# An even plan of fillers for eight pipelined cross attentions, wide weight loads outside the steps, and query stacks placed by TensorE

## The chip, the cores and the metric

The kernel runs as one program on all 8 cores of one Trainium2 chip. Cores 0 to 3 share one die, cores 4 to 7 the other. Each core has TensorE (PE in the rows, its weight loads PEld), VectorE (DVE), ScalarE (ACT), GpSimd (POOL) and SyncE (SP), which here issues the DMAs. The metric is the device time in microseconds of the slowest core.

Each core computes the first layers for all 8 sequences ("slots"), and the last layers for its own sequence alone. The cores exchange nothing.

## The reference, cut to what matters

A decoder of four layers, each with an attention or a scan, a cross attention and a feed-forward part. The change touches the first cross attention, called l0x, and the loads of the weights of the feed-forward part behind it, l0f:

```python
x = x + _L0_xattn_ref(_layernorm(x), ctx_1024, Wq, Wkv, Wout)   # x (8, 56, 128), ctx_1024 (8, 1500, 128)
# in _L0_xattn_ref: 8 heads of 16
q  = (x @ Wq.T).reshape(B, T, H, D)
kv = (xmel @ Wkv.T).reshape(B, S, 2, H, D)
q, k, v = _rope(q, arange(T)) * scale, _rope(kv[:, :, 0], arange(S)) * scale, kv[:, :, 1]
attn = softmax(einsum('bthd,bshd->bhts', q, k), axis=-1)
out  = einsum('bhts,bshd->bthd', attn, v).reshape(B, T, C) @ Wout.T
x = x + _L0_ffn_ref(_layernorm(x), ...)                         # a small attention, then 8 experts, W1 and W2
```

## The kernel before

**Arithmetic.** Queries, keys and context are held as a high and a low fp16 half, and a product is the sum of three fp16 products. For the scores the three products stand on top of each other in the partitions: a "stack" has 3 x 32 rows, and row 96 carries minus the row maximum, so that one matmul with 97 rows gives the shifted scores.

**Work of l0x.** The 8 slots go through a pipeline of steps b = -1 to 8 (`steps0`). In step b the core does, for slot b, 12 score units (`score_unit`: four fp16 matmuls, 97 x 125 weights, 112 columns), 12 exponentials on ScalarE (L965), and 12 units of weights times values (`pv_unit`: eight fp32 matmuls, 125 x 17 weights, 56 columns; a trace counts each of them as two, hence x16); for slot b+1 the 12 row maxima (`max_unit`: one matmul of 500 columns and a reduction on VectorE, L1021), from which VectorE makes a diagonal (`DG`, L1043), TensorE a row (`SH`) and ScalarE a copy into row 96 (L960), which the scores of slot b+1 wait for. Slots b+1 and later are prepared by short items, the fillers:

- `T` (slot b+3): ScalarE makes the high half of a third of the context (L685), GpSimd the low half (L711). It needs the context load of the slot (`load_ctxt`, semaphore `ctxt_in`).
- `K`, `R` (b+3): three matmuls of 500 columns each for a third of the keys and of the rotated keys; VectorE multiplies them with the rope tables (L704), GpSimd adds them (L714).
- `H` (b+3): ScalarE (L693) and GpSimd (L717) split the keys into halves. SyncE then writes them to DRAM (`keep_keys`, L734) and reads them back as stacks (`stack_keys`, L783).
- `V` (b+1): twelve matmuls for a third of the values, copied by ScalarE (L689).
- `G`, `N`: twelve fp32 matmuls of ctx with itself for slots 2, 3 and 4 (`load_ctx`, L728) and a copy; a later layer uses them.
- `F` (b-1): the division by the row sums.

**Order.** Nothing is scheduled by a tool. `X0_PLAN` gives the fillers of 13 places in a step, `X0_HEAD` those of step -1, `X0_MAXIMA` and `HEAD_MAXIMA` the number of maxima at each place, `X0_BANKS` the PSUM banks; `ACT_LATE` and `DVE_LATE` move an item to a later place on that engine alone. Each engine walks through the same table in order and waits on semaphores, so an item that is not ready holds up all that stands behind it on its engine. In every place the fillers `T` and `SH` stand ahead of the exponential on ScalarE, the others behind it.

**Queries.** All queries are rotated at once (slots 0 and 1 first, `rotate(0, 2)`). Slots 0 and 1 are placed into stacks by 16 small matmuls with selection weights. Slots 2 to 7 go to DRAM (L811) and come back in six DMAs a slot (`stack_queries`, L805).

**DMA.** SyncE's queue is in order too. In a step b it has `load_ctxt(b+4)`, `keep_keys(b+3)`, the queries and keys of b+3, and in steps 0, 1, 6 and 8 a wide load of weights for l0f (`WIDE_LOADS`).

## Time and profile before

| | |
|---|---|
| median of 3 runs | 641.81 us (640.86 to 642.43) |
| the profiled execution | 644.69 us, span of the slowest core (1) 642.9 us |
| spans of the cores | 623.6 to 642.9 us |
| PE busy | 560.9 us (87%), 5983 matmuls |
| DVE, ACT, POOL busy | 346.0, 333.1, 206.8 us |
| DMA | 52.97 MB, mean 82 GB/s |
| l0x on core 1 | from 108.6 us to about 295 us of the span |

All rows below are from core 1, whose span is the longest. "Idle before <- X" is the time in which an engine stood still, and what ended it. In the table of windows, PEclk is the granted TensorE clock as a share of 2.4 GHz: 1.00 is the level of 2.4, 0.50 that of 1.2 GHz. A step of l0x shows in the trace as the stretch between the first scores of two slots: these start at 147.55 us (slot 0), 170.0, 188.9, 209.9, 228.8, 247.7, 264.9 and 281.2 us (slot 7).

### The profile page before, as it was taken

The page shows a single profiled execution, that of the slowest core. Times are in us where ns is not written, and L with a number is a line of the kernel's source. Part 1 is how long each engine was busy: PE and PEld are TensorE (multiplying, and loading weights), DVE is VectorE, ACT ScalarE, POOL GpSimd, SP SyncE. Part 2 cuts the span into 40 slices and gives each one's busy share as a digit, 9 for nine tenths or more (in the row PEclk, how much of TensorE's full clock was granted, in tenths as well). Part 3 has the DMA queues.
Part 4 walks back from the last instruction along what each step waited for, and adds up shares of the span by engine and source line. Part 5 has one row for each costly group of instructions (what it writes and reads, how often), then busy time and mean ns, then how long its engine had stood idle before and what let it go on. Part 6 is the DMA issues. An engine that isn't in the chain of part 4 may idle for free.

```text
span 642.9 us, 14147 instructions; the slowest of 8 cores (623.6 to 642.9 us)
## 1 busy us (share of the span) xinstructions
PE 560.9 (87%) x5983; PEld 367.0 (57%) x5983; DVE 346.0 (54%) x672; ACT 333.1 (52%) x630; POOL 206.8 (32%) x168
## 2 busy tenths in 40 slices
PE   4979888578999999999979888997779889999897
PEld 2335665334666567677447554444657677566566
DVE  1488432176666775612477623664564563653563
ACT  2122444024645655564967625996437465277373
POOL 1593322053644557800209990000035710000000
PEclk8587789775999999999999876999899998899998
DMA  8610145515488653851000010001711615200000
GB/s 259 208 45 2 49 88 155 93 49 141 139 240 256 168 139 126 203 160 55 8 2 3 1 34 0 2 2 47 313 49 49 80 21 71 30 2 2 2 2 3
DMA packets 14244, 52.97 MB, mean 82 GB/s; under 512 B 4444, under 2 KB 4700, under 8 KB 12902
## 3 DMA queue, kind: packets, MB, share of 16 engines
q1 hardware_dynamic: 14182, 52.07, 30.3%
q8 instruction: 47, 0.77, 0.5%
q14 instruction: 15, 0.12, 0.1%
HBM read 44.18 MB, written 7.89 MB: 81 GB/s over the span
## 4 chain that ended last, share of the span: by engine, by line
PE 50%; DVE 24%; ACT 9%; DMA 7%; issue 5%; POOL 5%; SPq 0%; DVEq 0%; ACTq 0%; POOLq 0%
PE PS L256 49%; DMA R<-ctx 5%; DVE MX L1021 4%; DVE KS L704 2%; DVE MX L2156 2%; POOL WB L1123 2%; DMA W<-small 2%; POOL WB L1124 2%; ACT R L1374 1%; ACT R L1382 1%; DVE PX L534 1%; ACT RS L320 1%; DVE DG L1043 1%; ACT KS L1180 1%; DVE Z L555 1%
## 5 line engine op out<-in xcount | busy, mean ns | idle before, releaser
L1021 DVE TENSOR_REDUCE MX<-PS 128x1 f32<-128x500 f32 x96 | 60.3, 673 | 31.7 <-PE PS L256 31.2
L256 PE MATMUL PS<-IDH 128*128 128x256 f16 x504 | 69.6, 282 | 0.0
L256 PEld LDWEIGHTS PS<-IDH 128*128 128x128 f16 x504 | 50.1, 104 | 12.0 <-issue 3.0
L714 POOL TENSOR_TENSOR KS<-KS 128x500 f32<-128x500 f32 x24 | 29.8, 1240 | 81.1 <-DVE KS L704 81.1
L256 PEld LDWEIGHTS PS<-QS,KS 97*125 97x125 f16 (+1 forms) x480 | 45.3, 144 | 14.5 <-issue 3.5
L256 PE MATMUL PS<-QS,KS 97*125 97x112 f16 (+1 forms) x480 | 49.7, 228 | 0.7 <-ACT QS L960 0.7
L256 PE MATMUL PS<-KS,QS 96*128 96x500 f16 (+1 forms) x120 | 46.2, 416 | 4.5 <-DVE MX L1021 2.1
L256 PE MATMUL PS<-QS,WB 128*128 128x448 f16 (+1 forms) x240 | 46.4, 311 | 0.0
L1861 POOL TENSOR_SCALAR WB<-WB 128x512 f32<-128x512 f32 x8 | 12.6, 1579 | 101.5 <-ACT DG L1849 80.4
L256 PE MATMUL PS<-KS 56*64 56x56 f32 (+3 forms) x616 | 31.4, 237 | 9.5 <-DVE KS L1695 2.3
L256 PE MATMUL PS<-R 125*128 125x128 f32 (+2 forms) x202 | 32.6, 313 | 7.4 <-DMA R<-ctx 7.1
L256 PEld LDWEIGHTS PS<-KS 64*64 64x64 f32 (+3 forms) x616 | 28.9, 150 | 16.7 <-ACT KS L1405 5.0
L704 DVE TENSOR_TENSOR KS<-PS,KS 128x500 f32<-128x500 f32 x48 | 30.4, 669 | 13.7 <-PE PS L256 13.6
L256 PEld LDWEIGHTS PS<-R 125*128 125x128 f32 (+2 forms) x202 | 28.9, 218 | 13.3 <-issue 12.0
L256 PEld LDWEIGHTS PS<-QS,WB 128*128 128x128 f16 (+1 forms) x240 | 22.9, 116 | 20.5 <-issue 9.3
L2156 DVE TENSOR_REDUCE MX<-PS 128x1 f32<-128x500 f32 x48 | 30.3, 673 | 7.8 <-PE PS L256 7.6
L1123 POOL TENSOR_SCALAR WB<-WB 128x512 f32<-128x512 f32 x16 | 24.9, 1558 | 27.0 <-ACT WB L1116 27.0
L256 PE MATMUL PS<-R,WSO 128*128 128x500 f16 x126 | 33.2, 393 | 0.2 <-DVE R L1561 0.2
L693 ACT ACTIVATE R<-KS 128x500 f16<-128x500 f32 x24 | 14.9, 620 | 33.8 <-POOL KS L714 33.8
L717 POOL TENSOR_TENSOR R<-KS,R 128x500 f16<-128x500 f32 x24 | 27.1, 1139 | 9.3 <-ACT R L693 8.8
L1202 DVE TENSOR_TENSOR KS<-KS 128x448 f16<-128x448 f32 x32 | 19.4, 623 | 18.4 <-ACT KS L1180 18.4
L312 ACT ACTIVATE SQ<-PS 128x224 f32<-128x224 f32 (+1 forms) x27 | 8.6, 321 | 35.7 <-PE PS L256 35.5
(374 smaller groups left out, 1196.7 us busy)
## 6 DMA issues: line engine op xcount, KB each, us to landing
KS<-k_halves SPq DMA_DIRECT2D x26, 375.0 KB, 6.8
k_halves<-R SPq DMA_DIRECT2D x10, 750.0 KB, 3.9
R<-ctxt SPq DMA_DIRECT2D x9, 750.0 KB, 13.1
R<-ctx SPq DMA_DIRECT2D x8, 750.0 KB
WB<-big SPq DMA_DIRECT2D x4, 1024.0 KB, 13.7
WB<-big SPq DMA_DIRECT2D x2, 1536.0 KB, 9.9
W<-small SPq DMA_DIRECT2D x1, 2280.5 KB, 11.7
WB<-k_halves SPq DMA_DIRECT2D x6, 375.0 KB, 5.5
```

Of the source, the lines that this page charges most:

```text
L256: return PE.matmul(out_, l, r, start=start, stop=stop, skip_group_check=skip)
L312: A.activation(part(name, SQ, h), centred(name, h), ACT.Square).then_inc(sem("square_ready"), 1)
L693: A.activation(KHL[:, 0, cut], KT[:, c, 0, :], ACT.Copy).then_inc(sem("k_high"), 1)
L704: V.tensor_tensor(KT[:, c, r, :], PS[:, n, 0:500], ROPE_K[:, r * SK + c * 500:r * SK + (c + 1) * 500], ALU.mult).then_inc(sem("k_free"), 1)
L714: G.tensor_tensor(KT[:, c, 0, :], KT[:, c, 0, :], KT[:, c, 1, :], ALU.add).then_inc(sem("k_whole"), 1)
L717: G.tensor_tensor(KHL[:, 1, cut], KT[:, c, 0, :], KHL[:, 0, cut], ALU.subtract).then_inc(sem("k_split"), 1)
L1021: V.tensor_reduce(MX[:, u1, c:c + 1], PS[:, MAX_BANKS[c % len(MAX_BANKS)], 0:500], AX.X, ALU.max).then_inc(sem("m_done"), 1)
L1123: link(pool, "pool_chain", G.tensor_scalar(raw, raw, SPLIT_GAIN, None, ALU.mult))
L1124: G.tensor_tensor(halves[:, 1], raw, halves[:, 0], ALU.subtract).then_inc(sem("proj_split"), 1)
L1202: V.tensor_tensor(HH[:, m % 4, 1, :], HW[:, m % 4, :], HH[:, m % 4, 0, :], ALU.subtract).then_inc(sem("l0f_low"), 1)
L1861: link(pool, "pool_chain", G.tensor_scalar(raw, raw, SPLIT_GAIN, None, ALU.mult))
L2156: V.tensor_reduce(MX[:, o, c:c + 1], PS[:, OWN_MAX_BANKS[c % 3], 0:500], AX.X, ALU.max).then_inc(sem("own_max"), 1)
```

## The change

1. **New tables.** `X0_PLAN`, `X0_HEAD` and the counts of maxima are written anew: the keys stand in the first places of a step, the values in the middle, and there is a maximum in nearly every place up to the tenth. A new filler `U` is `T` for slot b+4, at places 9 to 11; it takes the place of `T` in the plan. `SH` stands at the last place, and the scores of the next step wait for it at their first unit.
2. **Order on TensorE.** In a place the first maximum now comes ahead of the scores, and the value products are done in pairs at every second place.
3. **Query stacks.** A new filler `P` (`place_queries`) makes the stack of slot b+2 with 16 matmuls of 56 columns in steps 0 to 5, and ScalarE copies it. The way through DRAM is gone, with its 37 DMAs.
4. **The Gram matmuls `G` of slot 2** go from ahead of and behind the placing of slots 0 and 1 to the tenth place of step -1; ten matmuls on `IDH` whose result nobody reads (`keep_clock`) stand where they were. In SyncE's queue `load_ctx(2)` goes behind `stack_keys(1)`.
5. **Wide loads.** 1.5 MB (`proj_in`) in step 4 instead of 0; what was loaded in steps 1 and 6 is one load of 4 MB issued when l0x has ended.

```diff
@@ -87,18 +87,18 @@
...
 STACK0, SHIFTROW = 3 * R0, 96
-X0_PLAN = "G0|G1 T0|G2 T1|G3 T2|N0||K0 R0|DG0 K1|R1 SH0 V0|K2 R2 H0|V1 H1|V2 F0 H2|"
-X0_HEAD = "T0 T1 T2|N0||K0 R0|H0|K1 R1|H1|K2 R2|Q0|DG0|SH0|Q1|H2"
-HEAD_MAXIMA = (0, 2, 2, 2, 1, 1, 1, 1, 2, 0, 0, 0, 0)
-ACT_LATE, DVE_LATE = {"V": 1, "H": 1, "R": 1}, {"F": 1, "T": 1}
+X0_PLAN = "K0|R0|K1|R1|K2 H0|R2|V0 H1|V1|V2 H2|F0 U0|DG0 P0 G0 G1 U1|G2 G3 U2|SH0 N0"
+X0_HEAD = "T0 T1 T2|||K0|R0|K1|R1 H0|K2|R2 H1|Q0|G0 G1 G2 G3|DG0 N0|SH0 H2|Q1 U0 U1 U2"
+HEAD_MAXIMA = (0, 2, 2, 1, 1, 1, 1, 1, 1, 2, 0, 0, 0, 0)
+ACT_LATE, DVE_LATE = {"V": 1, "H": 1}, {"F": 3}
 MAX_BANKS, SCORE_BANKS = (0, 5), (3, 4)
-X0_MAXIMA = (2, 2, 2, 1, 2, 2, 1, 0, 0, 0, 0, 0, 0)
+X0_MAXIMA = (1, 1, 1, 2, 1, 1, 1, 2, 1, 1, 0, 0, 0)
 LAG = 2
...
@@ -786,30 +786,17 @@
         WIDE_LOADS = {
-            0: (0, BAT["wo"], 0, "proj_in"),
-            1: (BAT["w1"], THIRD_CTXT, BAT["w1"], "big0_in"),
-            6: (THIRD_CTXT, NBIG, THIRD_CTXT, "big0_in"),
+            4: (0, BAT["wo"], 0, "proj_in"),
             8: (BAT["wo"], BAT["w1"], 0, "big0_in"),
+            9: (BAT["w1"], NBIG, BAT["w1"], "big0_in"),
         }
...
         def x0_sp(sp):
-            def stack_queries(slot):
-                for h in range(2):
-                    for n in range(3):
-                        r0 = R0 * n + HD0 * h
-                        src = qscr[:, Q_HALF[n], slot * S:(slot + 1) * S].rearrange(
-                            "(g h p) t -> h p g t", h=2, p=HD0)[h]
-                        sp.dma_start(qs0(slot)[r0:r0 + HD0, :, h, 0:S], src).then_inc(sem(f"q_in{slot % 2}"), 16)
             def step(b, has_d, has_c, has_b):
...
                     load_ctxt(sp, 3)
-                    sp.wait_ge(sem("x0_split"), 4)
-                    sp.dma_start(qscr[:, :, 2 * S:T], QH[:, :, 2 * S:T]).then_inc(sem("scratch_out"), 16)
-                    sp.wait_ge(sem("scratch_out"), 16 * 2)
                 if has_b:
...
@@ -817,7 +804,6 @@
...
                     need(sp, "m_ready", 12 if b < 0 else 0)
-                    stack_queries(b + 3)
                     stack_keys(sp, b + 3)
...
@@ -825,13 +811,24 @@
...
                     load_late(sp, b)
-                if b in WIDE_LOADS:
+                if b in WIDE_LOADS and b <= B:
                     load_wide(sp, b)
...
         QUERY_ROWS = w("query_rows").bitcast(f16)
+        def place_queries(n, first, end):
+            count = (end - first) * S
+            for g in range(G0):
+                for h in range(2):
+                    at_, rows_ = (g * 2 + h) * count, (g * 2 + h) * 96
+                    for x, (r0, r1) in enumerate(((0, 64), (64, 96))):
+                        last = mm(PS[r0:r1, n + at_ // T, at_ % T:at_ % T + count], QUERY_ROWS[:, rows_ + r0:rows_ + r1],
+                                  QH[:, x, first * S:end * S])
+            return last
         def x0_pe(pe):
...
@@ -840,25 +837,24 @@
...
             read = {0: ("x0_split", 2), 1: ("q_stacked", 2), 2: ("q_stacked", 2), 5: ("x0_split", 1), 7: ("g_copied", 2)}
-            for c in (0, 1):
-                prep_pe(pe, "G", 2, c, 7, read)
+            keep_clock(5, 6)
             pe.wait_ge(sem("rest_in"), 16)
             pe.wait_ge(sem("x0_split"), 2)
-            for g in range(G0):
-                for h in range(2):
-                    at_, rows_ = (g % 2 * 2 + h) * 2 * S, (g * 2 + h) * 96
-                    for x, (r0, r1) in enumerate(((0, 64), (64, 96))):
-                        last = mm(PS[r0:r1, 1 + g // 2, at_:at_ + 2 * S], QUERY_ROWS[:, rows_ + r0:rows_ + r1],
-                                  QH[:, x, 0:2 * S])
+            last = place_queries(1, 0, 2)
             last.then_inc(sem("x0_ends"), 1)
-            for c in (2, 3):
-                prep_pe(pe, "G", 2, c, 7, read)
+            keep_clock(5, 4)
             def step(b, has_d, has_c, has_b):
...
                     n = bank0(kind, c)
+                    if kind == "P":
+                        need(pe, *read[n])
+                        pe.wait_ge(sem("x0_split"), 4)
+                        place_queries(n, b + 2, b + 3).then_inc(sem("q_placed"), 1)
+                        read[n] = "q_stacked", b + 3
+                        return
                     if kind not in ("SH", "F"):
...
@@ -880,6 +876,10 @@
                 def score_unit(m):
+                    if m == 0:
+                        pe.wait_ge(sem("sh_copied"), b + 1)
+                    if m == 0 and b == 0:
+                        pe.wait_ge(sem("x0_split"), 3)
                     need(pe, "e_ready", b * KJ + m + 1 - len(SCORE_BANKS))
...
@@ -902,10 +902,7 @@
...
                     if c == 0:
-                        if b + 1 < 2:
-                            pe.wait_ge(sem("q_stacked"), b + 2)
-                        else:
-                            pe.wait_ge(sem(f"q_in{u1}"), 16 * 6 * ((b + 1) // 2))
+                        pe.wait_ge(sem("q_stacked"), b + 2)
                         pe.wait_ge(sem(f"k_in{u1}"), 16 * 3 * ((b + 1) // 2 + 1))
...
@@ -914,24 +911,24 @@
...
                        ks0(b + 1, STACK0)[:, g, third * 500:(third + 1) * 500]).then_inc(sem("m_ready"), 1)
-                if has_d:
-                    pe.wait_ge(sem("sh_copied"), b + 1)
-                if b == 0:
-                    pe.wait_ge(sem("x0_split"), 3)
                 for m, (maxima, other) in enumerate(lead0(b)):
+                    if has_c:
+                        for c in maxima[:1]:
+                            max_unit(c)
                     if has_d and m < KJ:
                         score_unit(m)
-                    if m < LAG and b > 0:
-                        pv_unit(b - 1, KJ - LAG + m)
-                    elif LAG < m < KJ and has_d:
-                        for k in ((0, 1) if m == LAG + 1 else (m - LAG,)):
+                    if m == 1 and b > 0:
+                        for k in (KJ - 2, KJ - 1):
+                            pv_unit(b - 1, k)
+                    elif m % 2 and m > 1 and has_d:
+                        for k in (m - 3, m - 2):
                             pv_unit(b, k)
                     if has_c:
-                        for c in maxima:
+                        for c in maxima[1:]:
                             max_unit(c)
                     for kind, c in other:
-                        if {"V": has_c and has_d, "F": b > 0, "K": has_b, "R": has_b, "G": b in G_SLOT, "SH": has_c}.get(kind, False):
+                        if {"P": 0 <= b < B - 2, "V": has_c and has_d, "F": b > 0, "K": has_b, "R": has_b, "G": b in G_SLOT, "SH": has_c}.get(kind, False):
                             short(kind, c)
...
@@ -955,6 +952,8 @@
...
                             prep_act(act, kind, b + 3, c, None)
+                        if kind == "U" and has_b and b < B - 4:
+                            prep_act(act, "T", b + 4, c, None)
                         if kind == "SH" and has_c:
...
@@ -965,7 +964,14 @@
...
                     for kind, c in other:
+                        if kind == "P" and 0 <= b < B - 2:
+                            act.wait_ge(sem("q_placed"), b + 1)
+                            A.activation(QUERY_STACKS[(b + 2) % 3][0:STACK0].rearrange("p (x t) -> p x t", x=8)[:, :, 0:S],
+                                         PS[0:STACK0, bank0(kind, c), 0:T].rearrange("p (x t) -> p x t", x=8),
+                                         ACT.Copy).then_inc(sem("q_stacked"), 1)
                         if kind == "V" and has_c and has_d:
+                            if c == 0:
+                                need(act, "p_ready", b * KJ)
                             prep_act(act, kind, b + 1, c, bank0(kind, c))
...
@@ -1071,6 +1077,8 @@
...
                             prep_pool(pool, kind, b + 3, c)
+                        if kind == "U" and has_b and b < B - 4:
+                            prep_pool(pool, "T", b + 4, c)
                     if m in (4, 10):
...
@@ -2333,14 +2341,12 @@
...
             first, end, place, signal = WIDE_LOADS[b]
-            if b < 1:
-                sp.wait_ge(*x_is(1))
             if place == 0 and first:
...
             if end == NBIG:
-                sp.wait_ge(sem("s_ready"), b * KJ)
+                sp.wait_ge(*x_is(2))
             sp.dma_start(WB[:, place:place + end - first], big0[:, first:end]).then_inc(sem(signal), 16)
...
@@ -2367,11 +2373,11 @@
...
             keep_keys(sp, 1)
+            stack_keys(sp, 1)
             load_ctx(sp, 2)
-            stack_keys(sp, 1)
             x0_sp(sp)
-            sp.wait_ge(*x_is(2))
+            load_wide(sp, 9)
             sp.wait_ge(sem("late_g"), 1)
...
```

**TensorE in step -1.** Before, from the last query projection to the first maximum (Y,W is the projection, R the context of slot 2 in the Gram matmuls, QH the placing of slots 0 and 1, KS,QS a maximum):

```order
L256 MATMUL PS<-Y,W 128x336 x2
L256 MATMUL PS<-R 128x128 [waits ctx_in,g_copied]
L256 MATMUL PS<-R 128x128 x2
L256 MATMUL PS<-R 128x128 [waits g_copied]
L256 MATMUL PS<-R 128x128 x2
L256 MATMUL PS<-QH,W 64x112 [waits x0_split,rest_in]
...
L256 MATMUL PS<-R 128x128 [waits g_copied]
L256 MATMUL PS<-R 128x128 x2
L256 MATMUL PS<-KS,QS 128x500 [waits x0_split,k_in0,q_stacked]
```

The same place now:

```order
L256 MATMUL PS<-Y,W 128x336 x2
L256 MATMUL PS<-IDH 128x256 x6
L256 MATMUL PS<-QH,W 64x112 [waits x0_split,rest_in]
...
L256 MATMUL PS<-IDH 128x256 x4
L256 MATMUL PS<-KS,QS 128x500 [waits x0_split,k_in0,q_stacked]
...
L256 MATMUL PS<-KS,QS 128x500 [waits m_done] x2
L256 MATMUL PS<-R 128x128 [waits ctx_in,k_free]
L256 MATMUL PS<-R 128x128 x2
```

The wait on `ctx_in` has moved from ahead of the placing to behind the last maximum of slot 0.

**ScalarE at the end of step 0.** Before, from the eighth exponential on (PX, XC, SQ, RS are the buffers of the exponentials, VA a copy `V`, R<-KS a filler `H`, R<-R or WB<-R a filler `T`):

```order
L965 ACTIVATE PX<-PS 125x448
L960 ACTIVATE QS<-PS 1x512
L965 ACTIVATE XC<-PS 125x448
L965 ACTIVATE SQ<-PS 125x448
L689 ACTIVATE VA<-PS 125x32x16
L965 ACTIVATE RS<-PS 125x448
L693 ACTIVATE R<-KS 128x500
L965 ACTIVATE PX<-PS 125x448
```

Now, from the ninth exponential to the first of step 1:

```order
L964 ACTIVATE XC<-PS 125x448
L689 ACTIVATE VA<-PS 125x32x16
L685 ACTIVATE R<-R 128x500
L964 ACTIVATE SQ<-PS 125x448
L689 ACTIVATE VA<-PS 125x32x16
L693 ACTIVATE R<-KS 128x500
L685 ACTIVATE R<-R 128x500
L964 ACTIVATE RS<-PS 125x448
L969 ACTIVATE QS<-PS 96x8x56
L685 ACTIVATE R<-R 128x500
L964 ACTIVATE PX<-PS 125x448
L959 ACTIVATE QS<-PS 1x512
```

The context halves of slot 4 (L685) now stand inside step 0; the copy of the placed queries is L969.

**SyncE's queue from the keys of slot 2 on.** Before (k_halves<-R writes keys, WB<-k_halves reads their stacks back, R<-ctx is the context for `G` of slot 3, R<-ctxt the context for `T` of slot 4):

```order
L734 DMA k_halves<-R 128x3000
L805 DMA QS<-q_halves 16x4x56 x6
L783 DMA WB<-k_halves 32x4x1500 x3
L728 DMA R<-ctx 125x1536
L723 DMA R<-ctxt 128x1500
```

Now:

```order
L734 DMA k_halves<-R 128x3000
L783 DMA WB<-k_halves 32x4x1500 x3
L728 DMA R<-ctx 125x1536
L723 DMA R<-ctxt 128x1500
```

Only the six query DMAs have gone; the four transfers around them keep their order.

## Rows read from the trace of the kernel before

**Rows 1.** Chain of waits, 104 to 162 us: start, us, what.

```profile
104.73 17.57 DMA R<-ctx
...
147.55 13.82 PE PS L256 x126
```

**Rows 2.** Timeline, 115 to 133 us: start, us, engine, line, what, [idle before <- releaser].

```profile
115.82 0.27 DVE L1006 TENSOR_TENSOR QH<-Z,QH 128x112 f16<-128x112 f32 x1
...
122.43 2.90 PE L256 MATMUL PS<-R 125*128 125x128 f32 x12 [6.40 <-DMA R<-ctx]
125.26 3.59 PE L256 MATMUL PS<-QH,W 128*64 128x112 f16 x16
...
128.95 0.97 ACT L948 ACTIVATE QS<-PS 96x448 f16<-96x448 f32 x2 [15.33 <-PE PS L256]
...
132.17 4.01 DVE L1021 TENSOR_REDUCE MX<-PS 128x1 f32<-128x500 f32 x6 [16.07 <-PE PS L256]
```

**Rows 3.** Windows: stretch, busy of each engine, PEclk, DMA share, GB/s.

```profile
116.10:122.40 6.30, 0.00 (x0) 0.00 (x0) 0.00 (x0) 0.00 (x0) 0.00 (x0) 0.82 0.66 116
122.40:137.20 14.80, 14.22 (x51) 8.55 (x52) 4.18 (x7) 2.77 (x6) 3.31 (x3) 0.50 0.19 56
137.20:147.50 10.30, 4.99 (x21) 1.76 (x19) 9.82 (x19) 1.83 (x3) 5.89 (x5) 1.00 0.02 6
147.50:161.10 13.60, 13.55 (x126) 7.93 (x127) 8.54 (x14) 5.95 (x12) 4.53 (x4) 0.50 0.70 173
...
188.90:209.90 21.00, 20.44 (x344) 14.70 (x340) 13.94 (x23) 11.50 (x25) 10.42 (x10) 1.00 0.81 248
209.90:228.80 18.90, 17.98 (x317) 11.81 (x315) 13.84 (x23) 11.32 (x23) 10.34 (x10) 1.00 0.57 149
...
247.70:264.90 17.20, 16.38 (x326) 13.07 (x322) 9.26 (x17) 9.38 (x20) 16.48 (x16) 1.00 0.54 144
264.90:281.20 16.30, 14.24 (x299) 10.31 (x297) 9.16 (x17) 8.42 (x17) 5.76 (x6) 1.00 0.85 210
```

**Rows 4.** SyncE's timeline, 147 to 156 us.

```profile
150.11 0.34 SPq L734 DMA_DIRECT2D k_halves<-R  x1
...
153.82 1.36 SPq L783 DMA_DIRECT2D WB<-k_halves  x3
155.23 0.40 SPq L728 DMA_DIRECT2D R<-ctx  x1
155.67 0.39 SPq L723 DMA_DIRECT2D R<-ctxt  x1
```

**Rows 5.** Line L723, the one transfer issued at 155.67 us.

```profile
DMA to landing us min/median/max: 15.0/15.0/15.0
```

**Rows 6.** Line L723, the one transfer issued at 218.36 us.

```profile
DMA to landing us min/median/max: 9.7/9.7/9.7
```

**Rows 7.** TensorE's timeline in step 3.

```profile
213.70 0.39 PE L256 MATMUL PS<-QS,KS 97*125 97x112 f16 x4
214.01 0.39 PE L256 MATMUL PS<-XC,VA 125*17 125x56 f32 x16
214.22 0.38 PE L256 MATMUL PS<-SQ,VA 125*17 125x56 f32 x16
214.53 0.38 PE L256 MATMUL PS<-KS,QS 96*128 96x500 f16 x1
```

**Rows 8.** Waits, 209.87 to 228.81 us: engine, line, what it waited for, us, times, longest.

```profile
PEld PS L256 <- DVE MX L1021: 1.8, 5, 0.5
...
PE PS L256 <- DVE MX L1021: 0.6, 3, 0.2
```

**Rows 9.** ScalarE's timeline, 209 to 211 us.

```profile
209.35 0.62 ACT L693 ACTIVATE R<-KS 128x500 f16<-128x500 f32 x1
209.86 0.60 ACT L689 ACTIVATE VA<-PS 125x512 f32<-125x512 f32 x1
```

**Rows 10.** Line L1116, the first use of the experts' weights.

```profile
L1116 ACT ACTIVATE WB<-WB x16: 613/615/630, 337.5 to 372.9; 128x512 f16<-128x512 f32 x16
```

**Rows 11.** Line L2382, five loads issued from 445.5 to 448.4 us.

```profile
DMA to landing us min/median/max: 8.1/12.7/16.7
```

12 lines of the change are left out of this document (6 added, 6 removed).

## The prediction

> **What bounds the kernel now.** I read the chain of waits first. It ends in TensorE nearly everywhere, but ahead of l0x's steps it has a transfer: 17.57 us from the issue of slot 2's context, `load_ctx(2)`, at 104.73 to its landing, and the scores of slot 0 begin at 147.55 [rows 1]. The timeline shows what the wait covers: the rotated queries of slots 0 and 1 were ready at 116.1, TensorE stood still until 122.4 for the Gram matmuls `G`, the placing matmuls came at 125.3 behind half of them, and VectorE began its first maximum at 132.17 after 16.07 us of idleness [rows 2]. From there to the first scores VectorE is the bound, busy 9.82 of 10.3 us [rows 3].
>
> In steps 1 to 5 TensorE is the bound at the full granted clock: busy 17.98 of 18.9 us in step 3. In step 6, which has no keys to prepare, it is busy 14.24 of 16.3 [rows 3]. What is left of its own waits is VectorE's maxima, 1.8 + 0.6 us in step 3 [rows 8], because pairs of maxima are crowded into the first seven places.
>
> **The change part by part.** All sums are against the profiled execution, 644.69 us; the median of the runs is 641.81, which is 2.88 lower.
>
> *Step -1.* TensorE no longer waits for slot 2's context ahead of the placing. From 116.1: six dummy matmuls of 256 columns at the full clock, 0.6; the placing; 0.7 for the hand-over and the first of two copies of 0.49 [rows 2]. The 16 placing matmuls took 3.59 us at the 1.2 GHz level [rows 2, 3]. Granted 2.4 GHz they cost 1.8 if all of it scales and 3.6 if nothing does; I take 2.1, since TensorE was granted nearly the full clock until it stood still. The first maximum then starts on VectorE at 120.0 instead of 132.17. VectorE's list up to the diagonal is the same 12 maxima of 0.67 (4.01 over 6 [rows 2]) and six key products, and it has next to no gaps now, so 15.1 us pass to the first scores instead of 15.4: slot 0's scores start at 135.1 instead of 147.55, **-12.4 us** (-10.5 if the placing takes its old time). Slot 2's context is needed only behind the last maximum, near 130.5. It is issued behind `stack_keys(1)`, at about 107 since the key write no longer shares the rings with it; with its old 17.57 us it lands at 125. What is late next is slot 4's context, and that is the weak place of this plan.
>
> *Step 0.* Slot 4's context halves (`U`) now stand at place 9 of step 0 on ScalarE, ahead of the ninth-place exponential, the value copy and the placed queries. They need `load_ctxt(4)`. SyncE's queue still has the same four transfers in the same order: keys of slot 2 written, their stacks read, context of slot 3 for `G`, context of slot 4. Before, the write was issued 2.6 us after the first scores (150.11), the context at 155.67 [rows 4], and it took 15.0 us [rows 5]: landed at 170.7, 23.1 us after the first scores. That hurt nobody, as its reader stood in step 1. Now the write can be issued some 1.7 us after the first scores (slot 2's last `H` stands just behind `SH`), and the rest follows as before: landing at 22.0. ScalarE reaches `U0` when TensorE has passed nine places: 9 scores of 0.22, 6 value units of 0.21, 11 maxima of 0.22, 18 key matmuls of 0.215, 24 value matmuls of 0.06, changeovers of 1.0, then 1.4 for the exponential and a copy: 13.2 us. So ScalarE stands for 8.8 us, TensorE soon after it. Behind `U0` come exponential and value copy at intervals of about 0.5 [rows 9], the placing of slot 2's queries on TensorE (1.7, below), and on ScalarE its copy, `U2`, the last exponential and the shift row: 5.5 us. The step takes 27.5 us instead of 22.5: **+5.0**. The ends: if the context lands after 9.7 us, as where no other context was in flight [rows 6], the stall is 3.5 (-0.3); if it lands as late after the first scores as before, +6.1.
>
> The Trainium skill (DMA: Bandwidth & Descriptors, the section on why a DMA increments its semaphore by 16) says that a copy is spread over the largest number up to 16 that divides the slowest dimension of both sides. By that rule 125 partitions go over five engines and slot 4's context queues behind them on those five; its 15.0 against 9.7 us agrees.
>
> *The clock.* TensorE stood still for 6.3 us from 116.1; its granted clock fell in that stretch and was 0.50 for the 14.8 us behind it. After its idleness ahead of 146.5 it was 0.50 again from 147.5 to 161.1 [rows 3], and step 0 took 22.5 us where steps of its content take 18.9. A stall of 8 us at the end of step 0 will bring the same for step 1: **+3.5** (0 to 5.5, the latter since the new step is evenly bound by TensorE). The half clock at the start of step 0 costs nothing if it comes again, as the wait for the context hides it.
>
> *Steps 1 to 4.* (a) Value units are done in pairs. A score unit is followed by a value unit after 0.31 us, this by a second one after 0.21, and by an fp16 matmul after 0.31 [rows 7]; scores followed by fp16 matmuls take 0.22 (four starts 0.06 apart). A value unit that stands behind another saves 0.31 - 0.22 + 0.31 - 0.21 = 0.19; there are five more of these and `F`: -1.2. (b) Maxima one by one: of 2.4 us of waits [rows 8] I take back 1.7, as 0.67 us of maximum and as much of key product now meet 1.1 to 1.9 us of TensorE in each place. (c) `SH` stands at the last place; its way over ScalarE (about 1.05) is covered by one maximum only: +0.6. (d) The placing: 16 matmuls. At 1.2 GHz they started (3.59 - 0.28) / 15 = 0.22 apart, of which 112 columns are 0.09; so a changeover of 0.13 each. With 56 columns at 2.4 GHz: 16 x (0.023 + 0.064) = 1.4 if the changeover scales, 2.4 if it doesn't, 0.9 if there is none, as between scores. I take 1.7, nearer to the scaled one. (e) The placing waits for the copy of `V2`, which has two exponentials, `V1` and `U0` before it on ScalarE: +0.4. Sum -0.2 for steps 1 and 3. Step 4 has no `U`: -0.7. Step 2 has `G` crowded into places 10 and 11, behind the placing and ahead of the last scores: +0.3. Together **-0.8**; the cost of the placing alone moves this by -3 to +3.
>
> The Trainium skill (TensorEngine Tiling (Array Packing), Key Properties) says that changing the tiling mode drains TensorE, and speaks so against placing with 64 and 32 columns in turn. The 0.13 us of rows 2 fit; a drain on each of the 16 gives the 2.4 of the upper end.
>
> *Steps 5 to 7.* Step 5 gains by (a) and (b) what placing and `SH` cost: **+0.2** on 17.2. Step 6 has no placing: scores 2.6, values 2.5, maxima 2.6, 36 value matmuls 2.2, the rest 0.5, six changeovers 1.4, `SH` 0.6, waits 0.8: 13.2 instead of 16.3, **-3.1**. Step 7 has six pairs instead of single units: **-1.2**.
>
> *Loads.* The six query DMAs a slot go; they stood between transfers nobody waited for: 0. The 4 MB are issued when l0x ends, about 286; 5.6 MB took 19.6 us from the first issue to the last landing (16.7 behind an issue between 445.5 and 448.4 [rows 11]), so they and the own context land by 310. Their first reader runs at 337.5 [rows 10], then near 329: 0. `proj_in` lands near 255, its six splits on GpSimd are done 20 us later and needed at 293: 0.
>
> *Sum:* -12.4 + 5.0 + 3.5 - 0.8 + 0.2 - 3.1 - 1.2 = **-8.8 us**. 644.69 becomes 635.9, and the median 641.81 becomes **633.0 us**. Its own range, from the ends of the stall, the clock and the placing: 627 to 639.
>
> **Rivals.** *A, slot 4's context comes in time* (the rings drain faster, with no query traffic and a quiet chip). For it: after 9.7 us it would be there at 16.7. Against it: even then it is 3.5 us late, and the four transfers are unchanged. It needs a landing within 6 us of its issue. Then the stall's 8.8 and the clock's 3.5 go, and half of step 0 at half clock (2.0) comes back: 623.
>
> *B, the gain is eaten up.* The placing drains TensorE at every matmul (+4 over six steps), the clock costs 5.5 and the landing is a microsecond later: 640 to 641, no difference. For it: the 0.13 us a matmul at half clock.
>
> *C, slower: every step waits for its context.* `load_ctxt(b+4)` is issued about 3.7 us into step b, behind the stacks of the step, and `U0` comes at 13.2. It decides at a landing 9.5 to 10 us after the issue: 9.7 is the only row without a second context or a wide load in flight [rows 6], so there is no reserve. If they take 15.0 instead [rows 5], steps 1, 2 and 3 stall for 5 us each, and the clock drops in each of them, 3.5: +25, so 655 to 658. Against it: from step 1 to 3 nothing else is in the queue now.
>
> *D, the experts' load is late.* It would need less than 110 GB/s; in step 2 the core moved 248 [rows 3]. Each us behind 329 costs one.
>
> **How the numbers follow.** Forecast 0.53, A 0.16, B 0.14, C 0.14, D 0.03. What a measurement can tell from no change is 0.3%, 1.9 us. Faster: the forecast, A, and a quarter of B, 0.74. Same: most of B, 0.11. Slower: C, D, a little of B, 0.15. The range reaches down to A and up over B: 621 to 643.
>
> **What would show it.** The first maximum on VectorE near 120 and the first scores near 135; ScalarE's L685 in step 0 waiting 6 to 10 us for R<-ctxt; step 0 near 27.5 us, step 1 at half clock near 22, steps 3 and 4 at 18 to 19, step 6 near 13; the placing x16 in 1.4 to 2.4 us; L1116 not waiting for WB<-big. The forecast is wrong if L685 doesn't wait in step 0, or waits again in steps 1 to 3.

## The result: 1.1% slower, and where the time went

The changed kernel takes 650.92 us (median of 4 runs, 646.11 to 652.88). The ratio to the kernel before is 1.0113, with a 95% interval of 1.0075 to 1.0152. I had forecast 633.0 with a range of 621 to 643: the sign was wrong and the time lies outside the range. The profiled execution took 652.88 us; its slowest core is now core 3. In some executions several cores ran at a granted clock of 0.81 over the steps: ratios and medians of times leave out the executions that this made slow, and step lengths of an experiment are medians of the cores that did not run at 0.81.

Cores of the changed kernel, span and mean granted clock (before: 623.6 to 642.9 us):

```profile
core 1: 635.2 us, clock 0.916
core 2: 635.9 us, clock 0.913
core 3: 650.9 us, clock 0.884
```

I read the starts of the scores of each slot on all eight cores of both profiled executions. Half levels are the microseconds of a step in which the granted clock was 0.50. All are medians of the cores, and the first maximum is TensorE's matmul of it:

| stretch | before, us | changed, us | difference | forecast | at the half level, before / changed |
|---|---|---|---|---|---|
| rotated queries to first maximum | 12.7 | 3.8 | -8.9 | -12.4 with the next (core 1) | |
| first maximum to first scores | 15.7 | 16.2 | +0.5 | | 5.5 / 6.8 |
| step 0 | 22.4 | 29.7 | +7.3 | +5.0 | 13.2 / 14.2 |
| step 1 | 18.9 | 22.2 | +3.3 | +3.3 | 0 / 8.5 |
| step 2 | 21.0 | 23.3 | +2.3 | +0.3 | 0 / 3.9 |
| step 3 | 18.9 | 20.6 | +1.7 | -0.2 | 0 / 2.4 |
| step 4 | 18.9 | 20.4 | +1.5 | -0.7 | 0 / 4.1 |
| step 5 | 17.1 | 20.4 | +3.3 | +0.2 | 0 / 3.4 |
| step 6 | 16.3 | 12.9 | -3.4 | -3.1 | 0 / 0 |
| all behind it | 360.8 | 360.4 | -0.4 | -1.2 | |

Windows of core 3 in the changed kernel, steps 0 to 6 (columns as in rows 3):

```profile
133.10:162.40 29.30, 21.30 (x291) 13.99 (x291) 12.56 (x22) 14.09 (x27) 14.79 (x13) 0.75 0.50 145
162.40:184.70 22.30, 21.89 (x331) 14.85 (x331) 13.12 (x24) 11.84 (x23) 10.32 (x9) 0.81 0.46 121
184.70:208.20 23.50, 22.87 (x356) 16.83 (x356) 13.18 (x24) 11.99 (x24) 10.42 (x10) 0.91 0.46 124
208.20:228.30 20.10, 19.12 (x331) 13.35 (x331) 12.69 (x24) 12.08 (x24) 10.05 (x9) 0.95 0.46 129
228.30:247.60 19.30, 18.86 (x332) 13.37 (x332) 13.13 (x24) 10.43 (x20) 7.45 (x7) 0.94 0.48 139
247.60:270.10 22.50, 21.72 (x337) 17.50 (x337) 9.84 (x18) 9.13 (x17) 8.13 (x8) 0.79 0.61 186
270.10:283.60 13.50, 11.99 (x296) 9.64 (x296) 10.23 (x17) 8.54 (x17) 11.26 (x11) 1.00 0.23 83
```

The column to read is PEclk, the third from the right: before, it was 1.00 in every step from 2 on [rows 3]; now it is below 1.00 in all but step 6.

Waits of core 3 in step 0, 133.1 to 162.4 us:

```profile
PE PS L256 <- ACT VA L689: 5.2, 1, 5.2
ACT R L685 <- DMA R<-ctxt: 4.5, 1, 4.5
...
PE PS L256 <- POOL R L711: 2.6, 1, 2.6
```

The chain of waits there shows why: the context of slot 4 is issued behind the write and the stacks of slot 2's keys and the context for `G`.

```profile
134.94 3.79 DMA k_halves<-R
...
140.11 0.40 SPq L728
140.56 14.70 DMA R<-ctxt
```

It landed 22.1 us after the first scores (133.12); I had forecast 22.0.

What the forecast has no line for stands at the end of the ordinary steps. TensorE of core 1, step 3:

```profile
214.15 0.44 PE L256 MATMUL PS<-QS,KS 97*125 97x112 f16 x4
214.73 2.26 PE L256 MATMUL PS<-QH,W 128*64 128x56 f16 x16
216.93 0.43 PE L256 MATMUL PS<-QS,KS 97*125 97x112 f16 x4
...
219.18 0.68 PE L256 MATMUL PS<-QS,KS 97*125 97x112 f16 x4 [0.65 <-ACT QS L959]
```

and the windows of that place:

```profile
214.70:216.90 2.20, 2.17 (x16) 1.59 (x16) 0.67 (x3) 1.43 (x3) 1.64 (x2) 1.00 0.00 0
216.90:218.20 1.30, 1.30 (x39) 0.84 (x38) 0.00 (x0) 1.17 (x3) 1.30 (x2) 0.99 0.77 314
218.20:225.00 6.80, 6.15 (x54) 3.53 (x54) 2.73 (x6) 1.99 (x4) 1.50 (x3) 0.50 0.78 195
```

The placing (QH,W) ends at 216.9, and at 218.2 the granted clock falls to 0.50 for 6.8 us. TensorE had stood still nowhere in this step; its wait of 0.65 us for the shift row comes after the fall. On all eight cores 26 such falls begin in steps 1 to 5: 20 of them during a placing or up to 1.3 us behind it, ahead of the wait, 5 at the wait or up to 0.4 us behind it, and one behind a stop of 1.7 us with no placing near. So two theories: P, the clock falls behind the placing; S, it falls for the waits at the end of a step, which the old plan did not have.

### The profile page after: what moved, and what is told of

It is laid out like the page before. It is cut to its first block, busy times and chain, and to the rows that moved or that the text cites. A ratio compares the mean times of both kernels' runs of the same rounds, so it can differ in the third digit from the quotient of the medians.

```text
span 650.9 us, 14344 instructions; the slowest of 8 cores (635.2 to 650.9 us)
## 1 busy us (share of the span) xinstructions
PE 573.9 (88%) x6089; PEld 383.4 (59%) x6089; DVE 343.2 (53%) x672; ACT 336.3 (52%) x636; POOL 207.0 (32%) x168
## 4 chain that ended last, share of the span: by engine, by line
PE 54%; DVE 18%; ACT 11%; DMA 7%; issue 5%; POOL 5%; SPq 0%; ACTq 0%; DVEq 0%; POOLq 0%
PE PS L256 53%; DMA R<-ctx 2%; DMA R<-ctxt 2%; POOL WB L1131 2%; DMA W<-small 2%; POOL WB L1132 2%; DVE MX L2164 2%; ACT R L1382 1%; ACT R L1390 1%; ACT RS L320 1%; DVE KS L704 1%; DVE MX L1027 1%; DVE PX L534 1%; DVE PX L549 1%; ACT KS L1188 1%
## 5 line engine op out<-in xcount | busy, mean ns | idle before, releaser
L1027 DVE TENSOR_REDUCE MX<-PS 128x1 f32<-128x500 f32 x96 | 63.6, 673 | 51.3 <-PE PS L256 50.5
L256 PE MATMUL PS<-IDH 128*128 128x256 f16 x514 | 73.4, 289 | 0.0
L256 PEld LDWEIGHTS PS<-IDH 128*128 128x128 f16 x514 | 52.3, 106 | 13.8 <-issue 3.9
L256 PE MATMUL PS<-QS,KS 97*125 97x112 f16 (+1 forms) x480 | 51.1, 236 | 2.6 <-ACT QS L959 2.6
L256 PE MATMUL PS<-KS,QS 96*128 96x500 f16 (+1 forms) x120 | 47.9, 414 | 4.0 <-DVE QS L2159 1.6
L256 PE MATMUL PS<-QS,WB 128*128 128x448 f16 (+1 forms) x240 | 48.3, 323 | 1.0 <-ACT QS L959 0.7
L1869 POOL TENSOR_SCALAR WB<-WB 128x512 f32<-128x512 f32 x8 | 12.9, 1616 | 101.9 <-ACT DG L1857 79.3
L704 DVE TENSOR_TENSOR KS<-PS,KS 128x500 f32<-128x500 f32 x48 | 31.8, 672 | 21.0 <-PE PS L256 20.9
L256 PEld LDWEIGHTS PS<-QS,WB 128*128 128x128 f16 (+1 forms) x240 | 25.4, 127 | 24.7 <-issue 11.4
L256 PE MATMUL PS<-R,WSO 128*128 128x500 f16 x126 | 36.9, 414 | 2.8 <-POOL R L711 2.6
L256 PEld LDWEIGHTS PS<-KS 64*64 64x64 f32 (+3 forms) x616 | 28.0, 150 | 17.6 <-ACT KS L1413 6.8
L2164 DVE TENSOR_REDUCE MX<-PS 128x1 f32<-128x500 f32 x48 | 30.3, 672 | 9.0 <-PE PS L256 8.9
L1131 POOL TENSOR_SCALAR WB<-WB 128x512 f32<-128x512 f32 x16 | 25.0, 1560 | 23.3 <-ACT WB L1124 23.3
L256 PEld LDWEIGHTS PS<-R 125*128 125x128 f32 (+2 forms) x202 | 27.2, 213 | 5.9 <-issue 5.3
L1210 DVE TENSOR_TENSOR KS<-KS 128x448 f16<-128x448 f32 x32 | 19.4, 623 | 18.3 <-ACT KS L1188 18.3
## 6 DMA issues: line engine op xcount, KB each, us to landing
WB<-big SPq DMA_DIRECT2D x1, 4096.0 KB, 13.4
```

Of the source, the lines that this page charges most:

```text
L256: return PE.matmul(out_, l, r, start=start, stop=stop, skip_group_check=skip)
L704: V.tensor_tensor(KT[:, c, r, :], PS[:, n, 0:500], ROPE_K[:, r * SK + c * 500:r * SK + (c + 1) * 500], ALU.mult).then_inc(sem("k_free"), 1)
L1027: V.tensor_reduce(MX[:, u1, c:c + 1], PS[:, MAX_BANKS[c % len(MAX_BANKS)], 0:500], AX.X, ALU.max).then_inc(sem("m_done"), 1)
L1131: link(pool, "pool_chain", G.tensor_scalar(raw, raw, SPLIT_GAIN, None, ALU.mult))
L1210: V.tensor_tensor(HH[:, m % 4, 1, :], HW[:, m % 4, :], HH[:, m % 4, 0, :], ALU.subtract).then_inc(sem("l0f_low"), 1)
L1869: link(pool, "pool_chain", G.tensor_scalar(raw, raw, SPLIT_GAIN, None, ALU.mult))
```

## The experiments

Ratios are to the kernel before on the same chip. Step lengths are medians of the cores, except where a single core is named; they come from the one profiled execution of each kernel.

**1. The placing undone: `e1_queries_dram`.**

```diff
                        load_ctxt(sp, b + 4)
+                    if b == 0:
+                        sp.wait_ge(sem("scratch_out"), 16 * 2)
+                        stack_queries(2)
                     keep_keys(sp, b + 3)
...
                     stack_keys(sp, b + 3)
+                    if b >= 0:
+                        stack_queries(b + 3)
```

> The changed kernel, but the query stacks of slots 2 to 7 go through DRAM again, in SyncE's queue behind the keys of each step, so that no transfer of keys or context is issued later than in the changed kernel; the placing and its copy are gone. Theory P (the placing makes the granted clock fall behind it): steps 2 to 5, at the half level for 3.9, 2.4, 4.1 and 3.4 us in the changed kernel (medians of the cores), show no half level, and are 2.2 us shorter for the placing and 1.7 to 2 for the clock: about 19.4 (step 2), 16.6, 16.6 and 16.5 us instead of 23.3, 20.6, 20.4 and 20.4. With step 1 the time falls by 17 us or more, to about 633. Theory S (the wait for the shift row at the end of each step makes it fall): the half level stays, steps are 2.2 us shorter only, the time falls by some 12 us, to 638.

Measured: ratio 0.9757 (0.9662 to 0.9851), median 631.51 us. On cores 4 to 7 there was no half level in step 2, and at most 0.4 us in step 3. Core 5, steps 2 to 4:

```profile
175.00:194.10 19.10, 18.66 (x339) 14.25 (x339) 12.66 (x23) 11.30 (x22) 11.86 (x11) 1.00 0.63 175
194.10:211.80 17.70, 15.79 (x315) 11.39 (x315) 13.26 (x24) 11.58 (x23) 8.92 (x9) 1.00 0.55 126
211.80:228.10 16.30, 15.75 (x315) 11.35 (x315) 12.79 (x23) 9.89 (x19) 9.04 (x8) 1.00 0.57 156
```

Two of the four had a half level in step 4 (3.4 and 6.4 us), and both falls come in or up to 1.5 us behind a wait of 1.9 us for the shift row: without any placing a fall is rarer, but not gone. Over these four cores steps 2 to 5 are 2.7 to 4.7 us shorter than in the changed kernel: that is the placing, direct and by the clock. Theory P's 3.9 a step is in this range, theory S's 2.2 is not.

**2. The same placing with one change of width: `e2_grouped`, and again: `e11_grouped_again`.**

```diff
-            for g in range(G0):
-                for h in range(2):
-                    for x, (r0, r1) in enumerate(((0, 64), (64, 96))):
+            for x, (r0, r1) in enumerate(((0, 64), (64, 96))):
+                for g in range(G0):
+                    for h in range(2):
```

> The changed kernel, but in each placing the eight matmuls with 64 output partitions come first and then the eight with 32, so that the width changes once and not fifteen times. If the change of width is what costs (0.14 us from start to start with 56 columns in the changed kernel, where 56 columns alone are 0.023), the placing goes from 2.2 to 0.5 to 0.9 us, six times: 8 to 10 us less, and under theory P the half levels behind it get rarer too: to 636 or lower. If each small matmul costs 0.14 whatever stands beside it, nothing changes: 650.

> The changed kernel with the placing grouped by width, in five rounds, since its first measurement was too short for an interval: a ratio of 0.97 to 0.98 to the kernel before, that is 3.2 to 4 per cent under the changed kernel. Rival: its first fast runs were lucky, and the ratio is above 0.985.

Measured: e2 has too few executions for an interval, 625.28 and 631.84 us; e11 has a ratio of 0.9741 (0.9659 to 0.9822). TensorE of core 1 in e2, step 3:

```profile
213.81 0.75 PE L256 MATMUL PS<-QH,W 128*64 128x56 f16 x16
...
217.23 0.44 PE L256 MATMUL PS<-QS,KS 97*125 97x112 f16 x4 [0.95 <-ACT QS L959]
```

and its windows, steps 2 to 4:

```profile
178.50:199.20 20.70, 19.55 (x356) 14.86 (x356) 12.74 (x23) 12.12 (x24) 11.88 (x11) 1.00 0.52 151
199.20:217.20 18.00, 16.71 (x331) 12.10 (x331) 13.17 (x24) 11.92 (x24) 8.81 (x8) 1.00 0.51 130
217.20:234.30 17.10, 16.61 (x332) 12.06 (x332) 12.75 (x23) 10.39 (x20) 8.66 (x8) 1.00 0.51 145
```

The same 16 matmuls take 0.75 instead of 2.26 us: fourteen changes of width fewer, 0.11 us each. (With the width the written partitions and the half of the queries that is read change too; no run separates the three.) And in e2 the granted clock was 1.00 in steps 2 to 5 on all eight cores, although the wait for the shift row is no shorter (0.95 us).

That is not so in every execution. In e11, the same kernel, the clock fell three times in steps 2 to 5, on three of eight cores: twice 0.3 to 0.4 us behind this wait, once behind a stop of 1.5 us. Core 2, around the start of step 4:

```profile
215.77 0.44 PE L256 MATMUL PS<-QS,KS 97*125 97x112 f16 x4 [0.95 <-ACT QS L959]
...
216.10:219.50 3.40, 3.40 (x44) 1.92 (x42) 1.26 (x2) 1.09 (x2) 1.20 (x2) 0.51 0.51 147
```

In e6 (experiment 7, grouped too) it fell six times, each within 0.8 us behind this wait; in e10 (experiment 9), where the wait at the end of step 3 is 0.23 us, never in these steps. So P holds for most falls, and S for a few: in steps 1 to 5 there are 26 falls with the widths in turn, and none (e2) and three (e11) with the widths grouped.

**3. The wait filled: `e4_fill_wait`.**

```diff
+                    if m == 0 and has_d:
+                        keep_clock(5, 5)
                     if has_d and m < KJ:
                         score_unit(m)
```

> The changed kernel with five dummy matmuls of 256 columns, whose result nobody reads, at the start of each step, between the first maximum and the first scores, where TensorE stands idle for 0.5 to 0.8 us for the shift row. Theory S (this wait makes the granted clock fall): the half levels in steps 2 to 5 go, which is 7 us, less at most 0.3 us a step for what the dummies take beyond the wait: 645. Theory P (the placing ahead of it makes it fall): the half levels stay, and the time is that of the changed kernel or up to 2 us more: 650 to 653.

Measured: 1.0050 (1.0000 to 1.0100), between the two. The half levels shrank to 2.9, 3.6, 1.2, 2.5 and 1.7 us in steps 1 to 5 (8.5, 3.9, 2.4, 4.1, 3.4) and did not go. This points to a part of the wait in how long the clock is low, as e11 does; by the ratios alone the gain over the changed kernel (0.6%) is not clear of noise.

**4. The placing in halves: `e9_placing_in_halves`.**

```diff
-X0_PLAN = "K0|R0|K1|R1|K2 H0|R2|V0 H1|V1|V2 H2|F0 U0|DG0 P0 G0 G1 U1|G2 G3 U2|SH0 N0"
+X0_PLAN = "K0|R0|K1|R1|K2 H0|R2|V0 H1|V1|V2 H2|F0 U0|DG0 P0 G0 G1 U1|P1 G2 G3 U2|SH0 N0"
```

> The changed kernel, widths in turn as there, but the placing in two halves of eight matmuls, one in the tenth place and one in the eleventh, with scores and value units between them, in a PSUM bank of its own (that of the second maximum), so that nothing waits for it. The 2.2 us of work stay as they are; only the unbroken stretch of narrow matmuls is halved. If the length of that stretch is what the granted clock falls behind, steps 3, 4 and 5 lose most of the 2.4, 4.1 and 3.4 us that they spend at the half level (medians of the cores), 1 to 2 us of their length each: 18.7 (step 3) and 18.7 (step 4) instead of 20.6 and 20.4, and the time falls by some 6 us, to 645. If it is the sum of narrow work and of the wait at the end of the step that counts, the half levels stay, and the time is 650.

Measured: 1.0137 (1.0035 to 1.0238). Steps 3 and 4 lost their half level (0 and 0.7 us) and were 19.3 and 19.6 us; steps 2 and 5 kept it (3.4 and 6.1 us). Neither expectation holds; core 1, steps 4 and 5:

```profile
217.90:236.80 18.90, 18.73 (x332) 13.11 (x332) 12.78 (x23) 10.54 (x20) 7.88 (x7) 0.97 0.51 149
236.80:259.90 23.10, 22.63 (x338) 18.01 (x338) 10.27 (x18) 9.18 (x18) 9.20 (x9) 0.73 0.59 186
```

How the work has to lie for the clock to stay up is not settled by these runs. What is settled is that without the changes of width it falls far less often (experiment 2).

**5. Slot 4's context ahead of what it queued behind: `e3_ctxt4_first`.**

```diff
                     keep_keys(sp, b + 3)
+                    if b == -1:
+                        load_ctxt(sp, 4)
```

> The changed kernel, but the context of slot 4 is issued in step -1, right behind the write of slot 2's keys and ahead of the reading of its stacks and of the context of slot 3 for the Gram matmuls. It is issued about 2 us after the first scores instead of 7.4 and has the rings nearly to itself: it lands 10 to 12 us after them, and the high halves at place 9 of step 0, which ScalarE reaches after about 17 us, wait for nothing. My theory (the order in SyncE's queue makes the stall of 4.5 us on ScalarE and 5 us on TensorE): step 0 takes 24 to 25 us instead of 29.7, and step 1 is at the full level, 19.6 instead of 22.2: the time falls by 7 to 8 us, to 643. Rival: the stacks of slot 2, now behind it, are late for their maxima at the start of step 1; they would have to land later than 29 us after the first scores. Rival: the clock falls anyway behind the placing, then step 1 keeps some 2 us.

Measured: 0.9964 (0.9913 to 1.0016). The transfer, issued at 133.3 us on core 2, with the keys' stacks and the context for `G` behind it:

```profile
DMA to landing us min/median/max: 4.8/4.8/4.8
```

instead of 14.7; ScalarE waits for it nowhere, and step 0 is 23.7 instead of 29.7 us. The clock, though, fell behind the slow placing too, as the rival had it: step 1 stayed at 21.7 with 4.8 us at the half level, and step 2 was 23.7. By steps 0 to 2 that is 6 us under the changed kernel, by the ratios 1.5%. The context now stands ahead of the stacks of the keys as well as of the context for `G`, so the run does not say which of the two had held it up.

**6. Head alone: `e7_before_head_only`.** The kernel before, with `G` of slot 2 behind the maxima of step -1 and its context load behind `stack_keys(1)`:

```diff
-X0_HEAD = "T0 T1 T2|N0||K0 R0|H0|K1 R1|H1|K2 R2|Q0|DG0|SH0|Q1|H2"
+X0_HEAD = "T0 T1 T2|||K0 R0|H0|K1 R1|H1|K2 R2|Q0|G0 G1 G2 G3 DG0|N0 SH0|Q1|H2"
```

> The kernel before with one part of the change alone: the Gram matmuls of slot 2 go behind its last maxima of step -1, the dummy matmuls stand in their place, and the context of slot 2 is issued behind the stacks of slot 1. In the changed kernel 3.8 us passed from the rotated queries to the first maximum, in the kernel before 8.3 to 15.4 (median 12.7) on the cores. Theory: this gain is independent of the new plan: 8.9 us on a median core, up to 11 on the slowest, 631 to 635. Rival: TensorE's stretch from the first maximum to the first scores (15.7 us, bound by VectorE) gets longer by the Gram matmuls, which now stand ahead of the diagonal's row: 1 to 2 us less gain.

Measured: 0.9898 (0.9798 to 0.9997), 6.5 us. From rotated queries to first maximum 3.8 us, as in the changed kernel; to the first scores 15.9. The mechanism holds, and up to the first scores the gain is 8.7 us on a median core. But step 5 took 18.2 instead of 17.1 us, of it 0.7 us in TensorE's wait for the diagonal on core 3 (1.3 instead of 0.6); why is open.

**7. Value units one by one: `e6_grouped_unpaired`.**

```diff
-                    elif m % 2 and m > 1 and has_d:
-                        for k in (m - 3, m - 2):
+                    elif LAG < m < KJ and has_d:
+                        for k in ((0, 1) if m == LAG + 1 else (m - LAG,)):
```

> The changed kernel with the placing grouped, and the value units one at a time behind the scores again, at the places of the kernel before. The prediction took 0.19 us for each value unit that stands behind another, six of them in a step: 1.2 us a step. So steps 3, 5 and 6 should be 19.2, 17.6 and 14.1 us instead of 18.1, 16.5 and 12.9, and the time about 8 us above the grouped kernel's. Rival: TensorE is no longer the bound of such a step (VectorE's maxima or ScalarE are), then the steps grow by less than 0.5 us.

Measured: 0.9899 (0.9844 to 0.9954), against 0.9741 with pairs. Steps 3, 5 and 6: 18.9, 17.2 and 13.8 us instead of 18.1, 16.6 and 12.9: 0.6 to 0.9 us a step, not 1.2. The ratios differ by 1.6%, some 10 us, more than the steps add up to; that rest is not explained.

**8. Wide loads at their old places: `e8_grouped_old_loads` and, in the kernel before, at the new ones: `e12_before_loads_moved`.**

```diff
-            4: (0, BAT["wo"], 0, "proj_in"),
-            9: (BAT["w1"], NBIG, BAT["w1"], "big0_in"),
+            0: (0, BAT["wo"], 0, "proj_in"),
+            1: (BAT["w1"], THIRD_CTXT, BAT["w1"], "big0_in"),
+            6: (THIRD_CTXT, NBIG, THIRD_CTXT, "big0_in"),
```

> The changed kernel with the placing grouped, and the wide loads in steps 0, 1 and 6 as before. The prediction gave their move nothing, 0. So the time is that of the grouped kernel (fast runs 625 to 632). Rival: the 1.5 MB issued in step 0 and the third in step 1 share the rings with the contexts of slots 4 and 5, whose halves now stand one step earlier: ScalarE waits for slot 4's or 5's context for 3 to 6 us more, and the time is 3 to 8 us above the grouped kernel's; then the move was part of what the new plan needs.

Measured in e8: 0.9986 (0.9933 to 1.0040), 2.5% above the same kernel with the new places. The waits of the rival came, but the cost, 2.5%, is at least twice what it said. Step 2 takes 26.9 instead of 20.9 us (ScalarE waits 2.4 us for a context on core 6, 3.1 on core 2), step 6 18.3 instead of 12.9; both had a half level of 6.8 us. SyncE and TensorE of core 6 in step 6:

```profile
256.00 0.35 SPq L2353 DMA_DIRECT2D WB<-big  x1
...
261.38 0.37 PE L256 MATMUL PS<-KS,QS 96*128 96x500 f16 x1 [3.52 <-issue]
```

> The kernel before with one part of the change alone: the wide loads at the places of the changed kernel (1.5 MB in step 4 instead of 0, the rest when l0x has ended instead of in steps 1 and 6). With the placing grouped, the old places of the loads cost 6.3 us in step 2 (26.9 instead of 20.6) and 5.4 in step 6 (18.3 instead of 12.9, of it a stretch of 3.5 us in which TensorE stood still for nothing that the profile shows, 2 us behind the issue of the wide load). Theory M (the loads hurt only where the new plan needs its contexts a step early or where TensorE is dense): in the kernel before nobody waits for them, TensorE's wait of this kind in step 6 is 0.9 us, so steps 0 to 5 stay at 22.4, 18.9, 21.0, 18.9, 18.9 and 17.1 us, step 6 goes from 16.3 to 15.4, and the time stays or falls by 1 us: the prediction's 0 for the move holds for the old plan. Rival: the move is worth 3 us in step 6 and as much in step 2 already there: 636.

Measured in e12: 1.0057 (1.0020 to 1.0094). Steps 0 to 4 are unchanged, step 5 is 19.2 instead of 17.1 us, step 6 15.2 on four cores and 20.5 or more on the four where the clock fell at its start. Core 1, step 5:

```profile
251.57 0.43 SPq L2341 DMA_DIRECT2D WB<-big  x1
...
260.33 0.68 PE L256 MATMUL PS<-WSO,R 128*125 128x128 f16 x9 [1.25 <-issue]
```

Neither theory M nor its rival holds: the load took its cost along, from step 6 into step 5.

In both kernels TensorE comes to a stop within 9 us of a wide load's issue, in the middle of its work, for nothing that the profile shows: on all eight cores for 1.8 to 3.8 us in step 6 of e8, where e11, without a load there, has no such stop, and on all eight for 0.6 to 2.2 us in step 5 of e12. But a wide load is neither needed nor enough. Stops of 0.5 to 3.0 us of this kind stand in steps 0 to 4 of e11 and e5, where none is in flight, and step 5 of e11, which has one, shows none.

The traces say more about them. They count 48 packets of 16 KB of a queue named "instruction" in the whole program, 17 to 19 of them in steps 0 to 6 of a core. All 150 stops of this kind over 0.5 us in these steps, over all kernels here, end 1.2 to 1.9 us behind the end of such a packet. On core 6 of e8 the stop lasts from 257.86 to 261.38 us, and the one packet of this size there ends at 259.79 (packets, MB, share of 16 engines):

```profile
q8 instruction: 1, 0.02, 2.2%
```

So my reading is that TensorE's instructions came late. The traces bear it out, but no run was made to test it, and what makes the packet late is open.

**9. All repairs: `e5_best_try`, then the shift row too: `e10_shift_row_early`.**

```diff
-X0_HEAD = "T0 T1 T2|||K0|R0|K1|R1 H0|K2|R2 H1|Q0|G0 G1 G2 G3|DG0 N0|SH0 H2|Q1 U0 U1 U2"
+X0_HEAD = "T0 T1 T2|||K0|R0|K1|R1 H0|K2|R2 H1|Q0 U0 U1 U2|G0 G1 G2 G3|DG0 N0|SH0 H2|Q1"
-X0_PLAN = "K0|R0|K1|R1|K2 H0|R2|V0 H1|V1|V2 H2|F0 U0|DG0 P0 G0 G1 U1|G2 G3 U2|SH0 N0"
+X0_PLAN = "K0|R0|K1|R1|K2 H0|R2|V0 H1|V1|V2 H2|F0 U0|DG0 P0 G0 G1 U1|SH0 G2 G3 U2|N0"
```

The first pair of lines is in both, with the placing grouped and slot 4's context first; the second is e10's alone.

> The changed kernel with the placing grouped by width, the context of slot 4 issued right behind the write of slot 2's keys (step -1), and the high and low halves of slot 3's context one place ahead of the Gram matmuls of step -1 instead of at its end. Theory: the three costs are separate. With the placing grouped alone the steps took 27.4, 20.6, 20.6, 18.1, 17.5 and 16.5 us (medians of the cores). The stall on GpSimd's low halves at place 0 of step 0 (2.6 us) and the one on slot 4's context (4.9 us) go, and with them the half level in steps 0 and 1: step 0 20 to 21 us, step 1 18.7 to 19: 8 to 9 us less than the grouped kernel, 617 to 622. Rival: one of the stalls only moves (to GpSimd, which now has the halves of slot 3 ahead of the last split of slot 2's keys, and so to the key write), then 2 to 4 us of it stay.

> The kernel with the placing grouped, slot 4's context earlier and slot 3's halves earlier, and besides the shift row of the next slot at place 11 instead of 12, for which the placing gets the PSUM bank of the second maximum. In the grouped kernel TensorE stands still for 0.5 to 0.95 us at each start of a step until ScalarE has copied the shift row. Theory: this wait is the latest thing there, and goes: 0.5 to 0.9 us in each of seven steps, 4 to 5 us less, fast runs 619 to 626. Rival: ScalarE, which has the copy now ahead of its eleventh exponential, becomes late for the scores, and the time is the same.

Measured: e5 0.9736 (0.9666 to 0.9805), no better than e11, though core 7 took 19.3 and 18.7 us for steps 0 and 1 (27.8 and 20.6 on a median core in e11). The stalls did go: step 0 is 20.2 us on the median of cores 0, 1, 6 and 7, as the theory had it. Two things stood against it on other cores: 2 to 5 ran at a granted 0.81 through these steps, and on core 1 TensorE stood 3.0 us in the middle of a value unit in step 0, again for nothing shown, and the clock fell. How much of the missing 8 to 9 us each explains is open. e10: 0.9661 (0.9601 to 0.9722), median 621.36 us, the best kernel here, 3.4% under the one before and 4.5% under the changed one; it is 0.8% under e5, with intervals that overlap. Core 4, its fastest, steps 0, 1 and 3:

```profile
125.20:143.90 18.70, 16.29 (x291) 11.22 (x291) 14.93 (x24) 11.39 (x23) 10.57 (x10) 1.00 0.65 191
143.90:161.80 17.90, 17.14 (x331) 12.12 (x331) 12.72 (x24) 11.93 (x24) 10.08 (x9) 1.00 0.55 149
...
181.90:199.40 17.50, 16.87 (x333) 12.10 (x331) 13.20 (x24) 11.31 (x24) 9.00 (x8) 1.00 0.48 113
```

The wait for the shift row at the end of step 3 is 0.23 us there, and 0.95 us in e2 and e11.

## Why the prediction was wrong, by its own steps

**Step -1: right for core 1, too much for the result.** Core 1 took 31.4 us from its rotated queries to the first scores (15.4 and 16.0), and takes 18.1 (3.8 and 14.3): -13.3 against a forecast of -12.4. The placing of slots 0 and 1 took 2.63 us (I took 2.1). But on the other cores the wait had been 1 to 7 us shorter, and the slowest core is another one from execution to execution. The spans of the kernel before have a median of 634.2 us; I took a core's gain for the program's. That is 4 us of the miss.

**Step 0: the transfer right, the rest short.** The landing came at 22.1 us (22.0 forecast). ScalarE came later than I had it, at 17.6 (13.2), so it waited 4.5 us and not 8.8, and behind it 7.2 us followed and not 5.5. (The terms given for 13.2 add up to 13.4.) Two things were missing: TensorE waits 2.6 us at the first place of the step for GpSimd's low halves of slot 3's context (in the head's last place in the new table, which I had not followed over GpSimd), and the step ran at the half level for 14.2 us, which I had taken to cost nothing. Together +7.3, not +5.0. By the rule of the Trainium skill (DMA: Bandwidth & Descriptors, the section on why a DMA increments its semaphore by 16) a context of 125 partitions goes over five engines. The traces fit it as far as they go: slot 4's context took 14.7 us behind such a transfer and 4.8 ahead of it, but there it was ahead of the stacks of the keys too (experiment 5).

**The clock: missing in steps 2 to 5, and right in step 1 by luck.** This step failed. I had given the clock one fall, behind the stall, at 3.5 us, and nothing after. In step 1 the sum came out (+3.3), but not for that reason alone: with the stall gone step 1 was still 21.7 us (experiment 5), and with the stall kept and the placing grouped it was 20.6 (experiment 2), instead of 22.2. The fall came again in steps 2 to 5, for 3.9, 2.4, 4.1 and 3.4 us. By lines fitted through the eight cores, a step takes 0.4 to 0.8 us longer for each microsecond at the half level, and without any steps 2 to 5 would be 21.6, 18.7, 18.7 and 18.4 us. My numbers were 21.3, 18.7, 18.2 and 17.3. So the sum over the instructions was off by 1.9 us, of it 1.1 in step 5, where the wide load is (experiment 8), and the clock by some 7. I weighed TensorE's idleness alone. Experiment 2 shows what I should have priced beside it: the same work in another order keeps 1.00 on nearly every core.

**(d) The placing: 2.2 us, in the range of 0.9 to 2.4, and the wrong end taken.** I took 1.7 because the changeover seemed to scale with the clock. The Trainium skill (TensorEngine Tiling (Array Packing), Key Properties) says that a change of tiling mode drains TensorE, and rival B had 2.4 by it. The trace agrees with the rule: 0.11 us a change at 2.4 GHz, and 0.75 us for the 16 when there is one change; that the drain is what takes the 0.11 us no run shows by itself. B gave the price, but only as a direct cost; its second cost, the clock behind it, was larger.

**(a) to (c), (e).** Pairs are worth 0.6 to 0.9 us a step, not 1.2 (experiment 7). The changeover that they save, 0.31 - 0.22 = 0.09 us [rows 7], is about the size of a change of width; score and value units differ in width (125 and 17) and in type (fp16 and fp32), and no run says which it is. The late shift row costs 0.3 to 0.95 us of TensorE's idleness at each start of a step, where I had 0.6; with it one place earlier steps 3 and 5 are 17.6 and 16.0 us (e10) instead of 18.1 and 16.6 (e11). What (b) and (e) are worth no run shows by itself.

**Steps 6 and 7.** -3.4 (forecast -3.1), and -0.4 (-1.2) for step 7 and all behind it. The first is right in size, but partly by luck: in the kernel before, moving the wide load out of the step took 1.1 us off where the clock stayed up (experiment 8), and pairs give 0.9; I had given the load nothing.

**Loads: 0 was wrong both ways.** In the new plan the old places would have cost 2.5%; in the old plan the new places cost 0.6%. Line L1124, the first reader of the experts' weights, waits for none of them, so rival D did not happen.

**Rivals.** A fell, since the context was late. C fell: behind slot 4's, the contexts landed 7.9 to 10.1 us after their issue on core 3, and ScalarE waited for none. B came nearest, and its 640 to 641 was still 10 us short. No rival had the clock falling in steps without a stall. The chances, too, add up a little otherwise than written: 0.73, 0.10 and 0.17 instead of 0.74, 0.11 and 0.15.

**Beyond the sum.** 4 us of the miss are the head on the other cores, 2 step 0, 9 steps 2 to 5. Of the remaining 3 most is the spread: the slowest core is 10.8 us above the median of the cores now and was 8.7 us above it. The falls of the clock differ from core to core (step 5 took 18.1 to 23.9 us), and the slowest core collects most: core 3 had another 13.7 us at the half level from 284.5 on.

## What to carry to other kernels

When small matmuls of two widths (here 64 and 32 output partitions) alternate, count the changes of width and not the columns, and sort them by width first: here two lines in another order were worth 3.7% of the program's time (0.9741 against 1.0113). Take such a stretch as a risk for the granted clock, also where nothing waits, and look at the clock's column of every step before believing a sum of durations. Take a gain from all cores, not from the slowest one, and where a reader is moved a step forward, write down every transfer and every other engine's item that stands ahead of what it reads.

## What the runs showed of the hardware that I had not expected

- The granted clock fell to 0.50 behind 2.2 us of placing with TensorE never idle for more than 0.3 us in the seven microseconds before (core 1, 211.0 to 218.2). With the same work grouped it stayed at 1.00 in steps 2 to 5 on all eight cores of e2, and fell on three of eight in e11, twice just behind a wait of 0.95 us.
- A 750 KB context landed in 4.8 us ahead of its neighbours and in 14.7 behind them.
- TensorE stood still for 0.5 to 3.8 us at places without any wait, each time until 1.2 to 1.9 us behind the end of a 16 KB packet of the queue "instruction" (150 times over all traces, experiment 8). The longest, 3.5 to 3.8 us, came with a wide load in flight.
